# A decoder block with FP4 feed-forward on eight cores: VectorE operands moved to PSUM, and a new order of calls

## What was changed

- The number that is added in rounding (the scaled square) goes into PSUM in float32, not into a bfloat16 buffer in SBUF. For weights there is one buffer (banks 6 and 7) instead of a ring of three.
- Small operands of VectorE (the exponential in the softplus, the floor, the denominators' part, the maxima of activations, the head outputs) are in PSUM; some two-operand instructions become one-operand ones; one addition goes away through a strictly lower mask (`lt`) in the cumulative sum.
- The weight scales are computed on GpSimd, the inverses stay on VectorE.
- Other PSUM banks for several tiles, with other waits; table loads of ScalarE at other places; a new order of calls in all four streams.

```diff
-        return x, m.av[:, at:at + w], m.ag[:, at:at + w]
+        return x, m.av[:, at:at + w], bank[PIECE_BANKS[p]][:, 0:w]
...
-    bent = lambda u: m.wg[:, u % RING]
-    kv_ps = [bank[7][:, D + c * 2 * XH:D + (c + 1) * 2 * XH] for c in range(C)]
-    o_ps = [bank[6][:, 0:D], bank[4][:, 0:D]]
+    bent = ps[:, 6:8, :].rearrange("p b n -> p (b n)")[:, 0:UNIT]
+    kv_ps = [bank[5][:, c * 2 * XH:(c + 1) * 2 * XH] for c in range(C)]
+    o_ps = [bank[2][:, 0:D], bank[4][:, 0:D]]
...
-    qT_ps = [bank[6], bank[4]]
+    qT_ps = turn_ps
-    qk_ps = [bank[6], bank[5], bank[4]]
-    arg_ps = [bank[7], bank[7], bank[6]]
+    qk_ps = [bank[5], bank[6], bank[7]]
+    arg_ps = [bank[4], bank[4], bank[5]]
...
+        def weight_scales(u):
+            pool.wait_ge(s["w_max"], u + 1)
+            pool.tensor_scalar(m.w_scale[:, u], m.w_amax[:, u], SIXTH, LEAST, ALU.mult, ALU.max)\
+                .then_inc(s["w_scales_ready"], 1)
...
 def query_keys(n):
+            if n == 0:
+                pe.wait_ge(s["hid_ready"], 4)
+            else:
+                pe.wait_ge(s["wq_round"], UNITS)
...
 TensorE's order, from fc2(1, 1) on
-        sum_gates(0) turn_a(0) arguments(0) query_keys(0) turn_q(1) floor_sum(0) turn_weights(0) gates(1)
-        weigh(0) query_keys(1) turn_weights(1) sum_gates(1) turn_a(1) turn_weights(2) arguments(1) arguments(2)
-        floor_sum(1) query_keys(2) weigh(1) weigh(2) turn_weights(3..6) turn_xf(0) turn_weights(7)
+        turn_weights(0) query_keys(0) sum_gates(0) turn_q(1) turn_a(0) gates(1) arguments(0) floor_sum(0)
+        turn_weights(1) query_keys(1) sum_gates(1) weigh(0) turn_a(1) arguments(1) floor_sum(1) arguments(2)
+        turn_weights(2) query_keys(2) turn_weights(3, 4) weigh(1) turn_weights(5) weigh(2) turn_weights(6) turn_xf(0)
...
 bend_weights(u), ScalarE
-            if u >= RING:
-                act.wait_ge(s["wq_round"], u - RING + 1)
-            act.activation(bent(u), m.wv[:, u % RING], ACT.Square, scale=BEND).then_inc(s["wq_bent"], 1)
+            if u:
+                act.wait_ge(s["wq_round"], u)
+            else:
+                act.wait_ge(s["e_ready"], C)
+            act.activation(bent, m.wv[:, u % RING], ACT.Square, scale=BEND).then_inc(s["wq_bent"], 1)
...
 softplus_tail, VectorE (e and r in PSUM for the forget gates)
-    chain.step(dve.scalar_tensor_tensor(s2, e, 2.0, e, add, ALU.max))
+    chain.step(dve.tensor_scalar(s2, e, 2.0, None, add))
...
 floor, VectorE
-            chain.up(dve.scalar_tensor_tensor(m.nm[:, here], m.nm[:, here], DEN_EPS, m.sd[:, c:c + 1].to_broadcast([P, XH]),
+            chain.up(dve.scalar_tensor_tensor(nm_ps[c], nm_ps[c], DEN_EPS, m.sd[:, c:c + 1].to_broadcast([P, XH]),
...
-        def weight_scales(u):
-            inverses(m.w_amax[:, u], m.w_scale[:, u], m.w_inv[:, u], m.least[:], s["wq_scaled"])
+        def weight_inverses(u):
+            dve.wait_ge(s["w_scales_ready"], u + 1)
+            dve.reciprocal(m.w_inv[:, u], m.w_scale[:, u]).then_inc(s["wq_scaled"], 1)
...
-        piece_scales(1)
+        piece_scales(1, 2)
         scale_piece(1)
-        piece_scales(2)
+        product(0, 0)
         piece_round(1)
+        piece_round(2)
         finish_piece(1)
-        piece_round(2)
-        product(0, 0)
```

More of the change, by code:

```diff
@@ L144, in allot @@
     m.gt = sb("gt", [P, P])
+    m.lt = sb("lt", [P, P])
     m.ones = sb("ones", [P, P])
@@ L215, in allot @@
     m.v = sb("v", [P, C, XH, XD + 1])
[L216 to L219, removed]
+    m.lf, m.a, m.ga, m.xp_abs, m.xp_a, m.xp_part, m.den, m.sumsq, m.rh = (
+        sb(name, [P, C * XH]) for name in ("lf", "a", "ga", "xp_abs", "xp_a", "xp_part", "den", "sumsq", "rh"))
     m.rmax = sb("rmax", [P, S])
@@ L530, in norm_root @@
             root(m.rh[:, c * XH:(c + 1) * XH], m.den[:, c * XH:(c + 1) * XH], "rh_ready", c + 1, "den_ready")
+        kv_gate()
         masks()
+        weight_scales(0)
+        steps(0)
         skip_matrices()
-        steps(0)
         steps(1)
-        kv_gate()
         scale_weights(0)
+        weight_scales(1)
+        weight_scales(2)
+        scale_w_out()
         carried_inputs()
         scale_weights(1)
-        scale_w_out()
+        weight_scales(3)
+        scale_weights(2)
         rms_root(0, 0)
@@ L544, in _ @@
         rms_root(1, 0)
-        scale_weights(2)
+        rms_root(1, 1)
+        weight_scales(4)
+        weight_scales(5)
+        finish_weights(0)
+        scale_weights(3)
         residual_u(0)
         residual_u(1)
-        finish_weights(0)
         finish_weights(1)
-        rms_root(1, 1)
-        scale_weights(3)
         finish_weights(2)
@@ L921, in _ @@
         channels(3)
+        convolve(0)
         channels(4)
         z_rows(0)
-        convolve(0)
+        decays()
+        scores()
         z_rows(1)
-        decays()
         segments(0)
-        scores()
         turn_x(0)
-        turn_x(1)
         segments(1)
@@ L933, in _ @@
         mix(0)
+        turn_x(1)
+        carry()
         skip(1)
-        carry()
         turn_y(0)
@@ L954, in _ @@
         fc2(1, 1)
+        turn_weights(0)
+        query_keys(0)
         sum_gates(0)
+        turn_q(1)
         turn_a(0)
+        gates(1)
         arguments(0)
-        query_keys(0)
-        turn_q(1)
         floor_sum(0)
-        turn_weights(0)
-        gates(1)
+        turn_weights(1)
+        query_keys(1)
+        sum_gates(1)
         weigh(0)
-        query_keys(1)
-        turn_weights(1)
-        sum_gates(1)
         turn_a(1)
+        arguments(1)
+        floor_sum(1)
+        arguments(2)
         turn_weights(2)
-        arguments(1)
-        arguments(2)
-        floor_sum(1)
         query_keys(2)
-        weigh(1)
-        weigh(2)
         turn_weights(3)
         turn_weights(4)
+        weigh(1)
         turn_weights(5)
+        weigh(2)
         turn_weights(6)
         turn_xf(0)
+        gate_up(0, 0)
         turn_weights(7)
-        gate_up(0, 0)
+        turn_weights(8)
         gate_up(0, 1)
         turn_xf(1)
-        turn_weights(8)
         gate_up(1, 0)
@@ L1095, in exp_gates @@
             act.wait_ge(s["xp_abs_ready"], c + 1)
-            act.activation(m.xp_e[:, here], m.xp_abs[:, here], ACT.Exp, scale=-1.0).then_inc(s["xp_exp"], 1)
+            act.activation(xp_e[c], m.xp_abs[:, here], ACT.Exp, scale=-1.0).then_inc(s["xp_exp"], 1)
         def exp_arguments(n):
@@ L1107, in exp_floor @@
         def exp_floor(c):
-            here = slice(c * XH, (c + 1) * XH)
             act.wait_ge(s["nm_ps"], c + 1)
-            act.activation(m.nm[:, here], nm_ps[c], ACT.Exp, scale=-1.0).then_inc(s["nm_ready"], 1)
+            act.activation(nm_ps[c], nm_ps[c], ACT.Exp, scale=-1.0).then_inc(s["nm_ready"], 1)
         def head_squares(c):
@@ L1145, in bend_piece @@
             act.wait_ge(s[f"act_v{p}"], 1)
+            if p == 2:
+                act.wait_ge(s["hx_ready"], 2)
+            elif p == 7:
+                act.wait_ge(s["act_round"], 5)
+            elif p > 2:
+                act.wait_ge(s["h_ready"], 2 * PIECES[p][0] + PIECES[p][1] + 1)
             act.activation(g, v, ACT.Square, scale=BEND).then_inc(s["act_bent"], 1)
@@ L1183, in _ @@
         last_tap(4)
-        silu(0)
         silu(1)
@@ L1190, in _ @@
         silu_z(1)
+        load_table(ACT.Exp)
+        exp_segments(0)
         exp_decays()
-        exp_segments(0)
         exp_segments(1)
+        bend_weights(0)
         gated_square(0)
-        bend_weights(0)
         turned_y(0)
+        bend_weights(1)
         gated_square(1)
-        bend_weights(1)
+        sum_square(0)
         turned_y(1)
-        sum_square(0)
         normed(0)
         turned_xn(0)
+        sum_square(1)
         silu_gate(0)
-        sum_square(1)
+        bend_weights(2)
+        normed(1)
         silu_gate(1)
-        normed(1)
-        bend_weights(2)
         turned_xn(1)
@@ L1215, in _ @@
         exp_gates(0)
-        bend_weights(5)
+        save_weights(0)
+        turned(m.qT, 1, "qT_ps", "qT_ready", qT_ps)
+        exp_gates(1)
         exp_arguments(0)
-        turned(m.qT, 1, "qT_ps", "qT_ready", qT_ps)
         exp_floor(0)
-        exp_gates(1)
-        save_weights(0)
+        save_weights(1)
         head_squares(0)
-        save_weights(1)
-        save_weights(2)
+        exp_floor(1)
         exp_arguments(1)
         exp_arguments(2)
-        exp_floor(1)
-        bend_piece(0)
-        head_squares(1)
+        save_weights(2)
         save_weights(3)
         save_weights(4)
+        bend_piece(0)
         save_weights(5)
+        head_squares(1)
+        turned_xf(0)
         save_weights(6)
-        turned_xf(0)
-        load_table(ACT.Silu)
+        silu_up(0, 0)
         save_weights(7)
@@ L1263, in presets @@
             dve.memset(m.padded[:, :, 0:CONV - 1], 0.0)
-            for t, value in ((m.le, 1.0), (m.gt, 1.0), (m.ident_h, 0.0), (m.masked_h, 0.0), (m.lowest, LOWEST),
```

(115 more changed lines are left out.)

127 lines of the change are left out of this document (65 added, 62 removed).

## The computation

```python
# 1: Mamba-2 mixer, then a gated MLP, over the whole layer-normed input
zxbcdt = x @ in_proj_w.T                       # z | xBC | dt
xBC = silu(causal_conv4(xBC) + conv_b)
dt = softplus(dt_raw + dt_bias); dA = exp(-dt * exp(A_log))
h_t = h_{t-1} * dA_t + dtx_t B_t;  y_t = h_t C_t + D * xs
y = rms(y * silu(z)) @ out_proj_w.T
m = (a * silu(g)) @ fc2_w.T                    # a, g = split(rms(x + y) @ fc1_w.T)
# 2: mLSTM cell, q = layernorm(x), k = v = ctx, 4 heads
ig, fg = gate projections of [q, k, v]
log_D = cs_i - cs_shift_j + ig_j  (j <= i), cs = cumsum(log_sigmoid(fg))
C = (q k / 8) * exp(log_D - rowmax);  h = layernorm_head(C v / max(|sum C|, exp(-rowmax)))
# 3: feed-forward whose weights and activations are rounded to FP4
scale = max(|block of 16|) / 6;  q = GRID[searchsorted(MID, |x / scale|)] * sign * scale
h = silu(fp4_linear(x, w_gate)) * fp4_linear(x, w_up);  out = fp4_linear(h, w_down)
```

## The kernel as it stood

| | before |
|---|---|
| time, median of 3 | 108.56 us (108.5 to 116.95) |
| profiled execution, its own time | 108.54 us |
| its span, slowest core | 106.8 us (cores 104.8 to 106.8) |
| mean granted TensorE clock, by core | 0.979 to 1.0 |
| busy: TensorE, VectorE, ScalarE, GpSimd | 95.4, 82.9, 49.6, 52.7 us |

### One profiled run, no edit

The page is one execution under the profiler, slowest core; times in us unless marked ns, Lnnn a source line. Parts: engine busy times, 40 slices in busy tenths (PEclk is TensorE's granted clock), DMA queues, the critical chain, the costliest instruction groups (busy, mean ns, idle before and its releaser), DMA issues.

```text
span 106.8 us, 1700 instructions; the slowest of 8 cores (104.8 to 106.8 us)
## 1 busy us (share of the span) xinstructions
PE 95.4 (89%) x564; PEld 78.3 (73%) x564; DVE 82.9 (78%) x214; ACT 49.6 (46%) x116; POOL 52.7 (49%) x69
## 2 busy tenths in 40 slices
PE   5999999999999889999998969969997967989790
PEld 5989856569899689889997759759995634665540
DVE  6831899987748999996999889869475799997811
ACT  0513887923528363064336306434539455333370
POOL 2294292509802968907999819232323333543310
PEclk9999999999999999999999999995899999999998
DMA  2899999989710000000000000000000000000011
GB/s 65 112 279 303 313 317 343 369 278 283 282 59 0 0 6 0 0 0 3 3 6 0 0 0 0 0 0 0 0 9 0 0 0 0 0 0 0 0 49 49
DMA packets 3160, 8.35 MB, mean 78 GB/s; under 512 B 464, under 2 KB 1616, under 8 KB 2896
## 3 DMA queue, kind: packets, MB, share of 16 engines
q1 hardware_dynamic: 3008, 8.20, 25.2%
q10 hardware_dynamic: 144, 0.05, 0.2%
HBM read 7.99 MB, written 0.26 MB: 77 GB/s over the span
## 4 chain that ended last, share of the span: by engine, by line
PE 44%; DVE 40%; POOL 6%; issue 5%; ACT 3%; DVEq 0%
PE ps L901 6%; DVE wv L1480 4%; PE ps L617 4%; PE ps L740 3%; PE ps L816 3%; PE ps L651 3%; PE ps L688 3%; PE ps L633 3%; PE ps L894 3%; DVE wv L1481 3%; DVE weights L1507 3%; PE ps L587 3%; DVE weights L1506 2%; DVE w_amax L1472 2%; DVE w_scale L1467 2%
## 5 line engine op out<-in xcount | busy, mean ns | idle before, releaser
L730 PE MATMUL ps<-xnT,w_fc 128*128 128x128 f32 x128 | 14.9, 276 | 0.7 <-ACT xnT L1071 0.7
L730 PEld LDWEIGHTS ps<-xnT,w_fc 128*128 128x128 f32 x128 | 14.6, 192 | 1.0 <-ACT xnT L1071 1.0
L876 PE MATMUL ps<-w_gu,xnT 128*128 128x384 f32 (+1 forms) x32 | 9.9, 462 | 0.8 <-ACT w_in L1089 0.8
L471 POOL TENSOR_TENSOR wv<-ffn_w,w_inv 128x704 f32<-128x704 f32 x6 | 8.6, 1440 | 2.8 <-DVE w_inv L1468 2.8
L486 POOL TENSOR_TENSOR ffn_w<-wv,w_scale 128x704 f32<-128x704 f32 x6 | 8.2, 1384 | 3.2 <-DVE wv L1481 3.2
L504 POOL TENSOR_TENSOR rstd<-ve,minus_half 128x1 f32<-128x1 f32 x6 | 4.2, 703 | 10.7 <-DVE ve L1278 10.7
L876 PEld LDWEIGHTS ps<-w_gu,xnT 128*128 128x128 f32 x32 | 5.9, 190 | 4.1 <-ACT xnT L1004 1.0
L740 PE MATMUL ps<-w_fc,hid 128*128 128x256 f32 x32 | 7.6, 386 | 0.9 <-DVE hid L1363 0.9
L894 PE MATMUL ps<-w_in,steps 128*128 128x256 f32 (+1 forms) x24 | 6.8, 409 | 1.2 <-ACT steps L1130 0.9
L901 PE MATMUL ps<-ones 128*128 128x128 f32 x28 | 6.3, 425 | 1.1 <-DVE ones L1262 1.1
L740 PEld LDWEIGHTS ps<-w_fc,hid 128*128 128x128 f32 x32 | 5.8, 190 | 1.8 <-DVE hid L1363 1.2
(11 more groups left out here) (213 smaller groups left out, 238.4 us busy)
## 6 DMA issues: line engine op xcount, KB each, us to landing
ffn_w<-in_ffn_w SPq DMA_DIRECT2D x6, 352.0 KB, 10.4
w_fc<-in_w_fc SPq DMA_DIRECT2D x1, 2048.0 KB, 18.5
w_fc<-in_w_fc SPq DMA_DIRECT2D x1, 1024.0 KB, 20.0
w_in<-in_w_z SPq DMA_DIRECT2D x1, 512.0 KB, 8.6
w_out<-in_w_out SPq DMA_DIRECT2D x1, 512.0 KB, 12.8
w_in<-in_w_rest SPq DMA_DIRECT2D x1, 384.0 KB, 6.6
w_in<-in_w_first SPq DMA_DIRECT2D x1, 264.0 KB, 5.4
x<-in_x SPq DMA_DIRECT2D x2, 128.0 KB, 2.7
```

Of the source, the lines that this page charges most:

```text
L471: pool.tensor_tensor(blocks(m.wv[:, u % RING]), blocks(unit(u)), inner(m.w_inv[:, u], QB), ALU.mult)\
L730: last = pe.matmul(to[:, tile(j)], m.w_fc1[:, kk, col:col + P], m.xnT[:, kk, tile(c)], start=(kk == 0), stop=(kk == KD - 1))
L876: last = pe.matmul(to[:, 0:w], m.xT[:, c, k, :], m.w_gu[:, k, at:at + w], start=(k == 0), stop=(k == KD - 1))
```

## Expected

The prediction took TensorE to bound the kernel up to about 60 us and VectorE's serial chain to set the end. Savings of 4.6 us less 1 us for waits gave net 3.6 us: 105.0 us, 8 in 10 between 102.2 and 108.3.

## Timing with the edit

The edit cost 4.3% of the run time.

| | before | after |
|---|---|---|
| time, median | 108.57 us (108.5 to 116.95, 4 runs) | 113.04 us (112.86 to 114.05, 4 runs) |
| ratio to before, 95% interval | | 1.0434 [1.0327, 1.054] |
| profiled execution, its own time | 108.54 us | 113.17 us |
| its span, slowest core | 106.8 us | 111.4 us |
| mean granted TensorE clock, by core | 0.979 to 1.0 | 0.954 to 0.969 |

The account below looks back on a forecast made before the run.

Parts of the forecast that it names:

- Up to about 60 us TensorE sets the pace: Kernel's first part: TensorE's slices read 8 or 9 almost throughout, so most VectorE relief there lies under TensorE's work.
- The stretching of VectorE's two-operand instructions goes away: Instructions reading two SBUF operands beside GpSimd lose their delay; 12 weight roundings, 1.144 to 0.89 us each, give some 3 us.
- VectorE's serial chain behind 60 us sets the end: Forget gates, floor, head scales and activation rounding on VectorE set the end; relief on that path counted as 4.6 us.
- two weight rounds and the addition: Path to the end: two weight roundings ahead of the gates save 1.0 us, the 128x4 addition 0.9 us.
- took 1 us off for waits: Deduction for the single PSUM buffer of the rounding number, scales queued on GpSimd, and the new banks' waits.
- the floor, the rounding and its pair, the piece scales: Path to the end: floor saves 1.1 us, stretched rounding 0.6, its pair 0.6, late piece scales, merged or freed, 0.4.
- The net gain of 3.6 us behind the start: Whole kernel: 4.6 us saved on the path to the end, less 1 us for waits.
- The strongest way to the other side, TensorE stalled by the wait for all six weight rounds: Second scores wait ahead of the first weighing; GpSimd's late weight work stalls TensorE, clock falls: 110 us; over 2% slower 0.11.

## Afterwards

### Why the prediction was wrong

The prediction was 105.0 us in a range of 102.2 to 108.3 us, with a chance of 0.64 for faster; the kernel took 113.04 us, 4.3% more than the 108.57 us before.

The main cause is the issue of one small transfer at the start. ScalarE issued the table of small parameters as its first act; the change puts two table loads ahead of it, the first use of which waits for VectorE's presets. The transfer leaves at 2.8 us instead of 0.8 us, runs beside the large inputs and lands at 10.1 us. GpSimd's new first call and ScalarE's first computations wait for it, and TensorE has nothing to do for 5.0 us. With the transfer alone issued first, TensorE's first products start at 7.6 us and not at 12.6 us on the same core, and together with the first sixteen projections they take 3.3 us less, since the clock does not fall. The cores of a die that kept its clock took 103.2 us at the median with it and 110.3 us in the changed kernel. The time of that variant as a whole was 122.43 us, because other cores were granted only 0.80 to 0.83 of the clock; nothing here shows what set that off. With the late transfer and GpSimd's new first call built into the kernel before and nothing else, it took 116.2 us, 7.1% over its own time. With both taken out of the changed kernel, it took 0.977 of the time of the kernel before.

- **"Up to about 60 us TensorE sets the pace", so that nothing was counted at the start: this step failed.** TensorE sets a pace only as long as its first inputs come when they did. The sum had terms from 50 us on and none for the start, although the change reorders the first calls of ScalarE and of GpSimd, and gives the table loads a new wait. The missing term is 7.1 us by the medians of a die (110.3 against 103.2 us), 8.3 us on one core of it, and 7.7 us or 7.1% in the kernel before. The reading was not right for the kernel before either. TensorE's slices read 8 or 9 there, but its chain of work that ended last has 21.7 us of VectorE and 4.4 us of TensorE between 32.9 and 62.0 us.
- **The stretching of VectorE's two-operand instructions goes away: it held.** The weights' rounding fell from 1144 to 886 ns (0.89 us was forecast), the 128x4 floor from 1.33 to 0.16 us, the addition from 1.08 to 0.16 us. With the rounding number back in SBUF, the stretching returned (the two roundings took 1091 and 1478 ns), and GpSimd's own scaling went from 1384 to 1682 ns, so that the relief has two sides. The Trainium skill's page "SBUF — State Buffer", section "SBUF: two separate sides", says that VectorE and GpSimd share a pair of SBUF ports under an exclusive lock, which a VectorE instruction with two SBUF inputs takes against a GpSimd instruction that reads SBUF; these numbers agree.
- **VectorE's serial chain behind 60 us sets the end, so that its relief shortens the path there: this step failed too, by its size.** The sum put 1.9 us ahead of half 1's residual addition behind the gated MLP (two weight rounds and the addition) and 2.7 us behind it (the floor, the rounding and its pair, the piece scales), and took 1 us off for waits. In the variant with the transfer first, that residual addition starts at 59.55 us and not at 61.74 us (medians of the cores that kept their clock up to there), 2.2 us earlier. Behind it, cores at the full clock gained 0.7 us (40.3 against 41.0 us). The instructions there became as short as forecast, but the path went over to TensorE: behind the residual addition the chain has 23.7 us of TensorE and 7.6 us of VectorE in the changed kernel, against 10.0 and 20.8 us on a core of the kernel before with the full clock.
- **The net gain of 3.6 us behind the start: too large.** With the transfer first and GpSimd's key-gate addition back behind its masks, the change gave a ratio of 0.9771 [0.9724, 0.9819], about 2.5 us. Cores at the full clock give the same 2.5 us with the transfer alone issued first (102.4 against 104.9 us at the median). Putting the rounding number back in SBUF took about 1.1 to 1.5 us of that. How the rest divides between the small operands, the scales on GpSimd and the new order of calls stays open. That the 3.6 us comes near is in part luck, since its place was wrong.
- **The strongest way to the other side, TensorE stalled by the wait for all six weight rounds: not seen.** TensorE was busy for 10.00 of 10 us between 60 and 70 us in the profiled core. The kernel did become slower, but through a wait that the prediction did not name.
- **Two engines hung on the same transfer.** Moving GpSimd's key-gate addition back behind its masks, and nothing else, gave 111.49 us (1.0279), as ScalarE still waited.
- **The low clock is on the path.** With 22 more matmuls of ones at the start, three cores still had a gap of 0.9 to 1.6 us and fell to half the clock, and five had none and kept it. The sixteen projections took 5.39 us on the three and 3.70 us on the five, and of two cores that started their transposes together and had nearly the same clock later on, the one that kept its clock ended 1.6 us earlier.

### What to carry to other kernels

Read a diff of call orders from the first call of each engine on: what does it wait for, when is that issued, and what stood ahead of the issue before? A busy row says that an engine has work at that place, and neither that it is the limit there nor that the start is safe: look at the chain for the first. When a change takes time off the limiting engine, ask which engine is next; here TensorE took over, and only 0.7 of the 2.7 us that the prediction counted on the last part of the path were gained. When one late input is waited for by two engines, undoing one of the waits shows little, so repair the input itself.

### What the runs showed of the hardware

- The same transfer of small parameters (0.05 MB) issued at 0.8 us had landed before 3.7 us, when its first user ran; issued at 2.8 us it took 7.24 us, while the core's DMA engines were busy for 92% of the time and moved 233 GB/s in all. Two microseconds of delay at the issue became more than six at the landing. The Trainium skill's page "DMA: Bandwidth & Descriptors", section "Issuing engines are not separate DMA queues", says that transfers of all issuing engines run on the same 16 DMA engines and interleave; that ScalarE's transfer was slow beside SyncE's agrees with it.
- TensorE, idle from about 7 to 12 us, had a granted clock of 0.50 (its lower level, 1.2 GHz) between 12 and 16 us and 0.64 between 16 and 22 us, although it was busy for all of the second stretch. Sixteen projections took 6.17 us there and 3.56 us at 1.0 (2.4 GHz).
- With the idle time at the start filled but for 0.9 us on one core, the clock of that core still fell, and sixteen projections took 5.39 us; on cores without a gap it stayed at 1.00, and they took 3.70 us.
- On another chip, core 1 of the changed kernel with the transfer first and the key-gate addition behind the masks was granted 0.81 between 45 and 55 us, with TensorE busy for all of the 10 us. The Trainium skill's page "TensorE: Matmul & The Clock Gate", part 1, "Seeing it yourself", tells of a peak-current limit that holds a die at 13/16 of the clock, 0.8125. The number agrees. That the limit takes a whole die does not: with the transfer alone issued first, cores 2 and 3 were granted 0.824 on the mean while cores 0 and 1 of the same die had 0.984 and 1.000. No run here shows what set it off.
